# A decoder layer whose small TensorE steps are cut in halves and reordered beside attention, with the router's logits taken from the output projection's columns

**Profiler page.** One profiled execution on the slowest core, in us unless ns is written; L12 is line 12 of the kernel. 1 busy time (PEld: TensorE's weight loads), 2 busy tenths in 40 slices (PEclk: granted clock), 3 DMA queues, 4 the chain that ended last, 5 costly groups with the idle time before them and its releaser, 6 DMA issues.

```text
span 296.4 us, 10412 instructions
## 1 busy us (share of the span) xinstructions
PE 251.3 (85%) x4102; PEld 165.0 (56%) x4102; DVE 174.4 (59%) x546; ACT 169.8 (57%) x250; POOL 120.6 (41%) x163
## 2 busy tenths in 40 slices
PE   0946599999999999999999998988632999999960
PEld 0635256467667667657657654525221478877850
DVE  0553452457857857857857767655545166777661
ACT  2220257977977967977877868896320245454520
POOL 9423350250264254254254154200212027676674
PEclk9995589999999999999999999999955599999996
DMA  7094419659759649659849649241460123000000
GB/s 222 23 129 92 125 50 134 179 191 149 203 177 164 206 163 188 199 164 163 226 136 188 162 147 165 68 136 31 112 130 23 47 64 95 22 15 25 28 18 6
DMA packets 33988, 35.31 MB, mean 119 GB/s; under 512 B 3969, under 2 KB 29316, under 8 KB 33936
## 3 DMA queue, kind: packets, MB, share of 16 engines
q1 hardware_dynamic: 30696, 30.56, 44.6%
q0 software_dynamic: 1248, 2.14, 2.9%
q10 hardware_dynamic: 1992, 1.90, 2.4%
HBM read 17.13 MB, written 9.52 MB: 90 GB/s over the span
## 4 chain that ended last, share of the span: by engine, by line
PE 57%; issue 13%; POOL 9%; DMA 9%; DVE 6%; ACT 3%; ACTq 1%; POOLq 1%; SPq 1%; DVEq 0%
PE psO L431 17%; PE psS L431 16%; PE psX L431 11%; PE psY L431 9%; POOL out L1424 7%; ACT p L598 2%; DMA slots<-x2s,slot 2%; DMA xTb<-xT 2%; DMA outputs_and_sums<-oS 2%; DMA oT<-outputs_and_sums 2%; PE psG L1316 1%; DMA qst<-q_parts 1%; DVE rden L757 1%; PE psU L1316 1%; DMA q_parts<-qsplit 1%
## 5 line engine op out<-in xcount | busy, mean ns | idle before, releaser
L598 ACT ACTIVATE p<-psS 128x1024 f32<-128x1024 f32 x128 | 127.2, 1024 | 46.9 <-PE psS L431 45.9
L431 PE MATMUL psO<-p,vaug 128*32 128x256 f32 x1024 | 80.3, 383 | 3.0 <-ACT p L598 1.8
L431 PE MATMUL psS<-qst,kst 128*32 128x512 bf16 x1024 | 80.0, 383 | 0.5 <-DMA qst<-q_parts 0.5
L431 PEld LDWEIGHTS psS<-qst,kst 128*32 128x32 bf16 x1024 | 31.4, 97 | 23.2 <-issue 1.3
L431 PEld LDWEIGHTS psO<-p,vaug 128*32 128x32 f32 x1024 | 29.4, 110 | 25.9 <-ACT p L598 13.1
L1424 POOL DMA_INDIRECT out<-y,xs x23 | 23.9, 1039 | 5.4 <-issue 5.4
L882 POOL DMA_INDIRECT slots<-x2s,slot x16 | 16.3, 1018 | 23.6 <-DVE slot L122 20.3
L1286 DVE TENSOR_TENSOR hid<-silu,psU 128x352 f32<-128x352 f32 x23 | 12.0, 521 | 21.2 <-ACT silu L1390 21.2
L1390 ACT ACTIVATE silu<-psG 128x352 f32<-128x352 f32 x23 | 10.7, 464 | 21.0 <-PE psU L1316 21.0
L1420 POOL TENSOR_TENSOR rstd<-ve,half 128x1 f32<-128x1 f32 x23 | 13.0, 567 | 23.5 <-DVE ve L1303 23.1
L1316 PE MATMUL psYs<-down_sb,hidT 128*128 x138 | 19.4, 276 | 1.3 <-ACT hidT L1397 1.3
(11 more groups left out here) (183 smaller groups left out, 425.9 us busy)
## 6 DMA issues: line engine op xcount, KB each, us to landing
kst<-ksplit SPq DMA_DIRECT2D x64, 128.0 KB, 4.4
outputs_and_sums<-oS SPq DMA_DIRECT2D x7, 512.0 KB, 2.8
qst<-q_parts SPq DMA_DIRECT2D x30, 96.0 KB
gu<-gate_up SPq DMA_DIRECT2D x8, 352.0 KB, 5.0
ctxb<-ctxT SPq DMA_DIRECT2D x8, 256.0 KB, 3.6
oT<-outputs_and_sums SPq DMA_DIRECT2D x14, 128.0 KB
q_parts<-qsplit SPq DMA_DIRECT2D x8, 192.0 KB
xs<-slots SPq DMA_DIRECT2D x23, 66.0 KB, 1.8
```

The lines of the kernel that those rows point to most:

```text
L431: return nc.tensor.matmul(out_, l, r, start=start, stop=stop, **k)
L598: nc.scalar.activation(p2[:, c % NP2, :], psS[:, c % 2, :], ACT.Exp, scale=SCALE, bias=-CEILING).then_inc(probs_ready, 1)
```

**Timings so far.**

| what | value |
|---|---|
| median of three executions | 297.22 us (296.82 to 298.71) |
| the profiled execution: its own time, its span | 298.23 us, 296.4 us |
| mean granted TensorE clock | 0.928 |
| opening, until the first scores | 0 to 34.3 us |
| rounds 1 to 5 begin (scores and `q2`) at | 57.9, 80.1, 102.4, 124.7, 147.0 us, about 22.3 us each |
| rounds 6 and 7 begin at | 169.3, 190 us; round 7's last product at 210.1 us |
| round 8, until the experts' first matmul | 210.8 to 227.8 us |
| experts, 23 tiles | 227.8 to 296.4 us |
| busy: TensorE, VectorE, ScalarE, GpSimd | 251.3, 174.4, 169.8, 120.6 us |

**Task.**

```python
# x (8, 256, 128), ctx (8, 512, 128), fp32; 16 heads of 8, 8 experts of width 352
x = layernorm(x + self_attention(x))              # one head of 128, scale 1/sqrt(8)
x = layernorm(x + cross_attention(x, ctx, ctx))   # 16 heads
logits = x @ router_w.T; e = argmax(logits)       # one expert for each row
y = (silu(x @ gate_w[e].T) * (x @ up_w[e].T)) @ down_w[e].T
x = layernorm(x + y)
```

**Modification.** Six steps of TensorE (`HALVES`) are issued in two halves in two places. `nq` and `nk` (norms of queries and keys for a bound) move from the round in which the projections are made to the round after, right behind the projections in `SLOTS`. `x2T` and the logits' matmuls go: the router weights, multiplied with the output projection's weights once in the opening, stand as 8 more columns beside `wo2`, and `x1T` times the router is accumulated on the same columns; VectorE adds a bias term and mean times the router's column sums (`router_sums`). `y1` is put in chunks 10 and 11, `y2` in 12, `x1T` in 14, `ct` in 15. `DVE_ORDER` and GpSimd's order follow. The two router matmuls' weights come in a load of their own (`late_load`).

```diff
-END = ("y2", "x2T", "lg", "ct")
-PROJ = ("q2", "k2", "v2", "nq", "nk")
+END = ("y2", "lg", "ct")
+PROJ = ("q2", "k2", "v2")
+NORMS = ("nq", "nk")
 SELF = ("qk1", "v1", "s1", "p1T", "y1", "x1T")
 TURN = ("T0", "T1", "aT")
-SLOTS = {0: (("q2", "Y"), ("k2", "X")), 1: (("qk1", "Y"), ("T0", "X"), ("T1", "Y")), 2: (("aT", "X"), ("worst", "Y")),
-         3: (("s1", "Y"), ("v2", "X")), 5: (("v1", "Y"), ("p1T", "X")), 7: (("y2", "Y"),), 8: (("y1", "X"),), 10: (("x2T", "X"),),
-         11: (("nq", "Y"),), 12: (("lg", "X"),), 13: (("nk", "Y"),), 14: (("ct", "X"),), 15: (("x1T", "Y"),)}
-ORDER = tuple(s for n in range(CH) for s in SLOTS.get(n, ()))
-SLOT = {step: n for n, steps in SLOTS.items() for step, _ in steps}
+HALVES = ("k2", "qk1", "s1", "v2", "p1T", "y1")
+SLOTS = {0: (("k2", "X"), ("q2", "Y")), 1: (("k2", "X"), ("qk1", "Y"), ("T0", "X"), ("T1", "Y")), 2: (("qk1", "Y"), ("aT", "X"), ("worst", "Y")),
+         3: (("nk", "X"),), 4: (("nq", "X"), ("s1", "Y")), 5: (("v2", "X"), ("s1", "Y")), 6: (("v2", "X"),), 7: (("v1", "Y"),), 8: (("p1T", "X"),), 9: (("p1T", "X"),),
+         10: (("y1", "X"),), 11: (("y1", "X"),), 12: (("y2", "Y"),), 14: (("x1T", "Y"),), 15: (("ct", "X"),)}
+ORDER = tuple(dict.fromkeys(s for n in range(CH) for s in SLOTS.get(n, ())))
 
 OPENING = (("qk1", -2, "Y"), ("k2", -1, "X"), ("s1", -2, "Y"), ("v2", -1, "X"), ("qk1", -1, "Z"), ("p1T", -2, "X"), ("v1", -2, "Y"),
            ("y1", -2, "X"), ("s1", -1, "Y"), ("x1T", -2, "X"), ("q2", -1, "X"), ("p1T", -1, "X"), ("v1", -1, "Y"), ("y1", -1, "X"),
-           ("nk", -1, "Y"), ("nq", -1, "X"), ("x1T", -1, "Y"))
+           ("x1T", -1, "Y"))
 DVE_OPENING = (("k2", -1), ("s1", -2), ("v2", -1), ("p1T", -2), ("v1", -2), ("y1", -2), ("y1_statistics", -2), ("s1", -1), ("x1", -2),
-               ("x1T", -2), ("q2", -1), ("p1T", -1), ("v1", -1), ("y1", -1), ("y1_statistics", -1), ("nk", -1), ("nq", -1), ("x1", -1), ("x1T", -1))
-EXP_BEFORE = {"qk1": 2, "s1": 4}
-DVE_ORDER = ("outputs1", "early", "T0", "T1", "aT", "worst", "q2", "k2", "s1", "v2", "attended", "v1", "p1T", "y2", "y2_statistics", "y1", "x2", "outputs0",
-             "x2T", "y1_statistics", "nq", "lg", "x1", "nk", "ct", "x1T")
+               ("x1T", -2), ("q2", -1), ("p1T", -1), ("v1", -1), ("y1", -1), ("y1_statistics", -1), ("x1", -1), ("x1T", -1))
+EXP_BEFORE = {"qk1": 3, "s1": 6}
+DVE_ORDER = ("outputs1", "early", "T0", "T1", "aT", "worst", "q2", "k2", "nk", "nq", "s1", "v2", "attended", "v1", "p1T", "outputs0", "y1", "y1_statistics", "y2", "x1",
+             "y2_statistics", "lg", "x1T", "x2", "ct")
 
 
 def parts(i, B):
 
-    return ((END if 1 <= i <= B else ()) + (PROJ if 0 <= i + 1 < B else ()) + (SELF if 0 <= i + 2 < B else ())
+    return ((END if 1 <= i <= B else ()) + (PROJ if 0 <= i + 1 < B else ()) + (NORMS if 0 <= i < B else ()) + (SELF if 0 <= i + 2 < B else ())
...
+        sp.dma_start(*w["late_load"]).then_inc(w["late_in"], 16)
...
-        def step(name, i, p):
+        def step(name, i, p, half=None):
+
             beside_scores = 0 <= i < B
+            first, second = half != 1, half != 0
+            halves = range(2)[slice(None) if half is None else slice(half, half + 1)]
             mm = mm_columns if beside_scores else mm_whole
             turn = turn_columns if beside_scores else nc.tensor.transpose
             bank = ps[bank_of[name, i]]
             fill = at[name, i]
-            if fill > 1:
+            if first and fill > 1:
                 pe.wait_ge(taken[bank_of[name, i]], fill - 1)
             if name == "qk1":
-                pe.wait_ge(xT_in[i % 2], 16 * ((i + 2) // 2 + 1))
-                mm(bank[:, 0:S], w["wq1"], xTb[:, i % 2])
-                last = mm(bank[:, S:2 * S], w["wk1"], xTb[:, i % 2])
+                if first:
+                    pe.wait_ge(xT_in[i % 2], 16 * ((i + 2) // 2 + 1))
+                for n in halves:
+                    last = mm(bank[:, n * S:(n + 1) * S], (w["wq1"], w["wk1"])[n], xTb[:, i % 2])
...
             elif name == "y1":
-                pe.wait_ge(*taken_from("v1", i))
-                for n in range(QT):
+                if first:
+                    pe.wait_ge(*taken_from("v1", i))
+                for n in halves:
                     for kt in range(QT):
                         last = mm(bank[:, n * D:(n + 1) * D], p1T[:, kt, n * P:(n + 1) * P], v1[:, kt, :], start=kt == 0, stop=kt == QT - 1)
...
+                for n in range(KT)[slice(KT // 2 * halves[0], KT // 2 * halves[-1] + KT // 2)]:
                     last = mm(bank[:, n * D:(n + 1) * D], ctxb[:, n * P:(n + 1) * P], w["wv2"][:])
             elif name == "nq":
-                if i == -1:
-                    pe.wait_ge(heads_ready, 1)
-                pe.wait_ge(sq_ready, i + 2)
+                pe.wait_ge(heads_ready, 1)
+                pe.wait_ge(sq_ready, i + 1)
                 last = mm(bank[:, 0:S], w["heads"][:], sq[:])
             elif name == "nk":
-                pe.wait_ge(sk_ready, i + 2)
+                pe.wait_ge(heads_ready, 1)
+                pe.wait_ge(sk_ready, i + 1)
                 last = mm(bank[:], w["heads"][:], sk[:])
             elif name == "y2":
                 pe.wait_ge(aT_ready, i)
                 for n in range(QT):
-                    last = mm(bank[:, n * D:(n + 1) * D], aT[:, n * P:(n + 1) * P], w["wo2"][:])
-            elif name == "x2T":
-                pe.wait_ge(x2_ready, i)
-                for n in range(QT):
-                    last = turn(bank[:, n * P:(n + 1) * P], x2s[:, n, 0:D], w["ident"])
+                    at_ = n * (D + NE)
+                    mm(bank[:, at_:at_ + D + NE], aT[:, n * P:(n + 1) * P], w["wo2_and_router"], True, False)
+                    last = mm(bank[:, at_ + D:at_ + D + NE], x1T_of(i - 1)[:, n * P:(n + 1) * P], w["router"], False, True)
             elif name == "ct":
                 pe.wait_ge(chosen_ready, i)
                 last = count_chosen(mm, bank, r, w)
@@ -521,11 +534,8 @@
             elif name == "worst":
                 pe.wait_ge(worst_ready, 1)
                 last = nc.tensor.transpose(bank[0:1, 0:P], worst[:], w["ident"])
-            else:
-                pe.wait_ge(*taken_from("x2T", i))
-                for n in range(QT):
-                    last = mm(bank[:, NE * n:NE * (n + 1)], x2T[:, n * P:(n + 1) * P], w["router"][:])
-            last.then_inc(filled[bank_of[name, i]], 1)
+            if second:
+                last.then_inc(filled[bank_of[name, i]], 1)
...
-                        step(name, i, p)
+                        step(name, i, p, int(any(name == earlier for n in range(c) for earlier, _ in SLOTS.get(n, ()))) if name in HALVES else None)
                 if cross:
                     times_v(i, p, c)
         pe.wait_ge(w["first_in"], 16 * len(w["first_loads"]))
         for name, i, _ in OPENING:
             step(name, i, i % 2)
+        pe.wait_ge(bo2_ready, 1)
+        pe.wait_ge(w["late_in"], 16)
+        mm_whole(psO[:, 0, 0:NE], w["wo2T"], w["router"])
+        mm_whole(psO[:, 0, NE:2 * NE], w["route_consts"]["ones"], w["router"])
+        mm_whole(psO[:, 0, 2 * NE:3 * NE], bo2_cols[:], w["router"]).then_inc(router_done, 1)
         pe.wait_ge(vaug_cleared, 2)
         scores(0, 0, 0)
+        pe.wait_ge(router_taken, 1)
...
-                bank = read(name, i)
+                bank = read(name, i)[:, 0:QT * (D + NE)].rearrange("p (t d) -> p t d", t=QT)
                 dve.wait_ge(x1b_ready, i)
-                V.tensor_tensor(t2[:], bank[:, 0:QT * D].rearrange("p (t d) -> p t d", t=QT), x1b_of(i - 1), ALU.add).then_inc(t2_ready, 1)
+                V.tensor_tensor(t2[:], bank[:, :, 0:D], x1b_of(i - 1), ALU.add).then_inc(t2_ready, 1)
+                V.tensor_tensor(raw_logits[:], bank[:, :, D:D + NE], router_sums[:, 1:2].broadcast_to([P, QT, NE]), ALU.add).then_inc(raw_ready, 1)
                 dve.wait_ge(t2_ready, i)
+                dve.wait_ge(raw_ready, i)
                 dve.sem_inc(taken[bank_of[name, i]], 1)
             elif name == "y2_statistics":
                 statistics(t2, t2_ready, st2, st2_ready, mv2, mv2_ready, ve2, ve2_ready, i)
@@ -692,15 +710,13 @@
                 dve.wait_ge(negmax_ready, i + 3)
                 V.tensor_scalar(shift1[:], negmax1[:], SCALE, None, ALU.mult).then_inc(shift_ready, 1)
             elif name == "nq":
-                took(name, i, V.tensor_reduce(w["qnorm"][:, bass.ds(i + 1, 1)], read(name, i)[:, 0:S], AX.X, ALU.max))
+                took(name, i, V.tensor_reduce(w["qnorm"][:, bass.ds(i, 1)], read(name, i)[:, 0:S], AX.X, ALU.max))
             elif name == "nk":
-                took(name, i, V.tensor_reduce(w["knorm"][:, bass.ds(i + 1, 1)], read(name, i)[:], AX.X, ALU.max))
+                took(name, i, V.tensor_reduce(w["knorm"][:, bass.ds(i, 1)], read(name, i)[:], AX.X, ALU.max))
             elif name == "p1T":
                 bank = read(name, i)
                 V.reciprocal(rsum1[:], sum1[:]).then_inc(rsum_ready, 1)
```

(93 more changed lines are left out.)

**Forecast.** TensorE was taken to set the pace in rounds 1 to 5. To 297.2 us came 9.9 (waits 9.5, round 0's norms 0.4), less 5.5 given back in rounds 6 to 8: 301.6; predicted 301.5 us, range 291 to 307.

**Outcome.** Run time went up by 3.1%.

| | before | after |
|---|---|---|
| median of four executions | 297.48 us (296.82 to 298.71) | 306.24 us (305.99 to 308.82) |
| ratio, after to before | | 1.0311, 95% interval 1.0256 to 1.0367 |
| the profiled execution: its own time, its span | 298.23, 296.4 us | 308.82, 307.0 us |
| mean granted TensorE clock | 0.928 | 0.924 |

The change makes the kernel slower, by 8.8 us of the medians. The two profiled executions lie 10.6 us apart; that of after is its slowest of four. Some executions run in a slower state of the chip; all ratios and their intervals leave these out, so they differ a little from the quotients of the medians.

The account below looks back on a forecast made before the run.

Parts of the forecast that it names:

- About 2.3 us a round of waits, net 1.9.: Rounds 1 to 5: TensorE waits for the choice, then at k2 for the count's bank; 9.5 us over five rounds.
- 7.3 us of VectorE's list against 5 of TensorE's steps: Round's tail: VectorE from y1's second half until the bank is free, 7.3 us; TensorE reaches the next k2 in about 5.
- At best 0.4 us a round is removed.: TensorE, rounds 1 to 5: only x2T's 0.44 us from start to start goes; halves move work without removing any.
- The logits' 0.36 us: TensorE, each round: the logits' time was to stay, as narrow matmuls inside y2.
- About 3 us are given back in rounds 6 and 7.: Rounds 6 and 7: y2 comes later than the outputs it waited for (1.7 us of waits), and less work remains.
- Round 8 becomes shorter by 2.5 us.: Round 8, variance to slots: 6.7 us becomes some 3.5, less a later start by about 0.7.

**Why the prediction came out half right.**

The forecast was 301.5 us, slower by 4.3 us than the 297.22 known then; measured were 306.24 us, slower by 8.8, inside the stated range of 291 to 307 but at its end. The direction and the mechanism of rounds 1 to 5 were right, the size of the whole was half, because a gain forecast for rounds 6 and 7 did not come. By stages of the profiled pair the forecast fell short by 1.5 us in rounds 1 to 5, 4.5 in rounds 6 and 7 and 0.3 in round 8.

**The main cause of the measured outcome.** x1T in chunk 14, the count in chunk 15 and k2 put first in the next round, behind a y1 that ends in chunk 11, ask for VectorE's results sooner than it has them. TensorE, which takes its instructions in order, waited 2.04 us in the tail (the steps y1, y2, x1T and count, up to the next k2) of each of rounds 1 to 4 and 1.77 in round 5 (0.38 for x1, 1.14 or 0.87 for the expert choice, 0.52 for the count's bank, at k2), and these rounds took 2.0 to 2.5 us more. With y2 put ahead of y1, the count in 13 and x1T in 15, all else as changed, the kernel took 299.22 us, 1.0038 of the time before in place of 1.0311. With y2 put ahead but x1T and the count left in 14 and 15 it took 305.89 us (1.0251, an interval that overlaps the changed kernel's): the wait for the choice was gone and that for x1 had grown to 1.42 us. So with y2 first it is the chunks that decide: x1T one later and the count two earlier took 1.28 us from a round, and in these chunks the order of y1 and y2 only decides which wait shows. The chunks were not moved with y1 left first. And the chunks are not all of it: with y2 first, the count in 13 and x1T in 15 a round gained 1.23 us of the 2.13 it had lost. Of the 11.4 us by which the profiled execution of that kernel is shorter than the changed one's, 6.0 lie in rounds 1 to 5, 4.0 in rounds 6 to 8 and 1.5 ahead of them.

**"About 2.3 us a round of waits, net 1.9."** This came from 7.3 us of VectorE's list against 5 of TensorE's steps between y1 and the next k2. Right: in the trace of round 4 it is 7.5 us (150.41 to 157.92) against 5.5, 2.04 us of waits. What was not in the sum is 1.0 us of smaller waits a round, 0.47 of it for ScalarE behind v1; some come with the halves. With the steps whole again and the tail as changed, rounds took 23.92 us in place of 24.44; with the tail undone too, the halves made no difference (23.21 us with them, 23.22 without). The five rounds cost 11.0 us where 9.5 were forecast.

**"At best 0.4 us a round is removed."** The logits' 0.36 us were said to stay, but the narrow matmuls inside y2 cost 0.12, and TensorE's work fell by some 0.7 us. Yet it is no gain. With the folded logits alone the kernel took 298.99 us, 1.0028 (0.9989 to 1.0067) of the time before: in the chunks left without a step ScalarE's pace (1.02 us a chunk against 0.87) held TensorE up for 0.8 us a round. The windows of before, TensorE 24.96 and ScalarE 19.75 us of 25, are averages and do not show that.

**"About 3 us are given back in rounds 6 and 7."** The forecast took away a wait of 1.7 us for the outputs and some work, and put no new wait in. This is the step that failed: the two rounds cost 1.5 us more (+2.35 and -0.81). The wait for the outputs in y2 did go, but round 6 ended in a new one of 2.83 us: k's load was issued 1.0 us later after the outputs' copy than before, and the scores of batch 7 were reached 17.65 us after that copy in place of 19.03. That the loads of k and q end it is read from what the scores wait for; no run moved the loads alone. With y2 put ahead, the count in 13 and x1T in 15 the wait was 0.56 us; in the five other variants it was 1.1 to 2.4, also in two without the waits for x1, the choice and the bank (2.36 and 1.13). And the wait cost more than itself: the granted clock stood at 0.50, the 1.2 GHz level, for the 3.3 us behind it, where a chunk's scores and products took 0.95 to 1.09 us in place of 0.61 to 0.64. Half the pace for 3.3 us is about 1.6 us lost, an estimate from these rows. The Trainium skill, "TensorE: Matmul & The Clock Gate", Part 1, says that activity releases the gate and idleness puts the clock at 1.2 GHz; this trace agrees, with 0.50 in 202.7 to 206 us, behind 2.83 us of idleness, and 1.00 from 206 us. That part may not be in every execution: the clock fell behind this wait in three traces, each of the slowest execution of its kernel's four, and did not in the other four. Were the whole 1.8 us by which the profiled pair lies further apart than the medians in these two rounds, they would still have given back 0.3 us where 3 were forecast.

**"Round 8 becomes shorter by 2.5 us."** Right: 2.17 us. From the variance to the slots it took 2.90 in place of 6.74 us, better than the 3.5 forecast, and the later start cost 1.5 us in place of 0.7.

**What stays open.** With whole steps, norms early in the round and the tail undone, rounds still took 23.22 us, 0.7 more than with the folded logits alone. Its trace has waits of 0.55 us before qk1, where k2 now stands ahead of q2, and of 0.22 us behind nk; neither was tried alone. And the tail added to the kernel with the folded logits alone cost only 1.7 us of time (300.71 against 298.99), though the waits for x1 and the choice were back whole and each of rounds 2 to 5 took 1.2 us more. There q2 still stood ahead of k2 and the wait for the count's bank was absent. Rounds 7 and 8 gave back 3.2 us, and the traces, 5.0 us apart, are not of typical executions; the rest is not accounted for. So the same two waits cost less in time there than in the changed kernel, and why is open.

**What to carry to other kernels.**

When steps of an in-order engine are moved, count for each the chunks between what it needs and where it stands, and add up the other engine's list over that stretch: 7.5 us of VectorE's list against 5.5 of TensorE's steps cost 2.0 us a round. Putting another step first in the list, with the chunks as they were, only moved the wait (rounds of 24.49 against 24.44 us). Work removed from the busiest engine gained nothing in chunks where another engine's pace was just behind it (1.02 against 0.87 us a chunk); spreading the remaining steps over the chunks is what to try then, and was not tried here. And look in the short last rounds for a transfer that the long ones covered.

**What the runs showed of the hardware.**

Behind an idle stretch of 2.83 us of TensorE in a busy round the granted clock stood at half for 3.3 us, and behind ones of 1.82 and 2.16 us at a mean of 0.64 and 0.65 over the next 3.3 us; after 1.13, 1.38 and 2.36 us it stayed at 1.00. So the length of the pause alone does not tell, and a pause can be paid for twice. Each of the three falls is in the slowest of its kernel's four executions, and none of the others is in the slowest of its ten. Narrow matmuls between wide ones were nearly free: the 8-column product with x1T, in eight instructions, took 0.06 us from start to start, and two such rows 0.12 us a round, where the 16 matmuls of the logits on their own had taken 0.36.
